# Value product of an attention step: three rounded products in the seventh slot instead of one float32 product in the third

### What does this kernel compute?

```python
# attention: x is layer-normalised first
q_c = hidden @ Wq_c.T + bq_c                      # 192 wide
q   = q_c @ Wq_up.T + bq_up                       # 32 heads of 128 + 64
kv  = hidden @ Wkv_c.T + bkv_c                    # 64 (shared latent) + 64 (rope part)
k_nope, v = split(kv[..., :64] @ Wkv_up.T + bkv_up)
attn = softmax(q @ concat(k_nope, kv[..., 64:]).T / sqrt(192))
out  = sum over heads of (attn @ v) @ Wo.T + bo
x = x + layernorm(out)
# feed-forward: weights are quantised to NF4 and back, in blocks of 64
h = silu(ln(x) @ dq(w1).T) * (ln(x) @ dq(w2).T)
x = x + layernorm(h @ dq(w3).T)
```

### What does the change do?

The value product in the steps takes `wv_now` and `ctx` split in `hi` and `lo` (`values_split`), in slot 6 (slot 7 in the last step), and writes bank 6 instead of bank 7. ScalarE rounds `ctx` at the end of slot 2 and the value weights of the next step at the end of slot 7; VectorE takes both low parts in slot 3, and its addition to `osum` moves from slot 3 to slot 7, behind the row maximum. TensorE's query product in slot 0 now waits for the addition of the step before; its latent product waits for `ctx` to be written instead of for the addition. Two more steps are written out ahead of TensorE's loop. The last two pairs keep the float32 product.

```diff
--- before.py
+++ after.py
@@ -139,6 +139,9 @@
         ("eps2", [P, 1], F32), ("fence2", [P, 1], F32), ("root2", [P, 2], F32),
     ])
     put(weights_at, [
+        ("ctx_hi", [P, S], F32R), ("ctx_lo", [P, S], F32R), ("wv_hi", [P, VD], F32R), ("wv_lo", [P, VD], F32R),
+    ])
+    put(weights_at, [
         ("w1_hi", [P, HT, FP], F32R), ("w1_lo", [P, HT, FP], F32R),
         ("w2_hi", [P, HT, FP], F32R), ("w2_lo", [P, HT, FP], F32R),
         ("w3_hi", [P, FT, H], F32R), ("w3_lo", [P, FT, H], F32R),
@@ -212,6 +215,7 @@
             sem(n) for n in ("score_psum", "max_done", "exp_done", "rcp_done"))
         inv_stored, inv_loaded = ([sem(f"{n}{u}") for u in range(2)] for n in ("inv_stored", "inv_loaded"))
         probt_psum, probt_done = sem("probt_psum"), sem("probt_done")
+        wv_hi_done, wv_split, ctx_hi_done, ctx_split = (sem(n) for n in ("wv_hi_done", "wv_split", "ctx_hi_done", "ctx_split"))
         ctx_psum, ctx_done, o_psum, o_added = sem("ctx_psum"), sem("ctx_done"), sem("o_psum"), sem("o_added")
 
         dq_loaded, dq3_loaded = sem("dq_loaded"), sem("dq3_loaded")
@@ -503,15 +507,19 @@
                 if j == 0:
                     pe.wait_ge(probt_done, 8 * n + 8)
                     pe.wait_ge(c_loaded[u], 8 * (n - u) + 16)
-                    if isinstance(n, int) and n == NP - 1:
-                        pe.wait_ge(ctx_done, n)
-                    else:
-                        after(pe, o_added, n)
+                    after(pe, ctx_done, n)
                 for s in range(2):
                     last = pe.matmul(bank(7)[s * C:(s + 1) * C, :], m["c_now"][:, u, j, :],
                                      m["prob_t"][:, u, s, j, :], start=(j == 0), stop=(j == TB - 1))
                 if j == TB - 1:
                     last.then_inc(ctx_psum, 1)
+
+            def values_split(n):
+
+                pe.wait_ge(wv_split, n + 1)
+                pe.wait_ge(ctx_split, n + 1)
+                three(bank(6), (m["wv_hi"][:, :], m["wv_lo"][:, :]),
+                      (m["ctx_hi"][:, :], m["ctx_lo"][:, :])).then_inc(o_psum, 1)
 
             def values(n, u, o):
 
@@ -562,9 +570,9 @@
                         for j in range(TB):
                             attend(n - 1, 1 - u, j)
                     if tau == 0:
+                        if not (isinstance(n, int) and n < 3):
+                            pe.wait_ge(o_added, n - 2)
                         queries(n, 1, u)
-                    if tau == 2 and not (isinstance(n, int) and n < 2):
-                        values(n - 2, u, bank(7))
                     if tau == 3 and not last:
                         queries(n + 1, 0, 1 - u)
                     if last and 3 <= tau < 3 + TB:
@@ -572,6 +580,12 @@
                             pe.wait_ge(q_split, 2 * NP)
                             pe.wait_ge(ffn_consts, 32)
                         project(0, tau - 3, bank(6))
+                    if tau == (7 if last else 6) and not (isinstance(n, int) and n < 2):
+                        if last:
+                            pe.wait_ge(y_done, TB)
+                        else:
+                            pe.wait_ge(q_split, 2 * n + 3)
+                        values_split(n - 2)
 
             pe.wait_ge(ident_in, 16)
             for t in range(TB):
@@ -583,8 +597,9 @@
             for b in range(B):
                 prelude(b)
             step(0, 0, first=True)
-            step(1, 1)
-            with pe.Fori(1, NP // 2 - 1) as i:
+            for n in range(1, 4):
+                step(n, n % 2)
+            with pe.Fori(2, NP // 2 - 1) as i:
                 for u in range(2):
                     step(2 * i + u, u)
             step(NP - 2, 0)
@@ -595,7 +610,7 @@
             turn_weights(0, 1)
             pe.wait_ge(probt_done, 8 * NP - 1)
             turn_weights(0, 2)
-            pe.wait_ge(y_done, TB)
+            pe.wait_ge(o_added, NP - 2)
             values(NP - 2, 0, bank(6))
             for j in range(TB):
                 attend(NP - 1, 1, j)
@@ -794,6 +809,16 @@
                 act.activation(m["prob_t"][:, u, s, :, t * P:(t + 1) * P],
                                bank(4 + tau % 2).rearrange("p (j q) -> p j q", j=TB), ACT.Copy).then_inc(probt_done, 1)
 
+            def value_weights_hi(n, u):
+
+                act.wait_ge(wv_loaded[u], 8 * (n - u) + 16)
+                after(act, o_psum, n)
+                split_hi(m["wv_hi"][:, :], m["wv_now"][:, u, :]).then_inc(wv_hi_done, 1)
+
+            def context_hi(n, u):
+                act.wait_ge(ctx_done, n + 1)
+                split_hi(m["ctx_hi"][:, :], m["ctx"][:, u, :]).then_inc(ctx_hi_done, 1)
+
             def sum_of_heads(b):
                 after(act, y_psum, TB * b)
                 act.activation(m["o_now"][:, :], m["osum"][:, bass.ds(b * S, S)], ACT.Identity,
@@ -819,6 +844,10 @@
                         sum_of_heads(0)
                     if tau == 4 and not last:
                         queries_hi(2 * n + 2, 0, 1 - u)
+                    if tau == 2 and not (isinstance(n, int) and n < 2):
+                        context_hi(n - 2, u)
+                    if tau == 7 and not first and not last:
+                        value_weights_hi(n - 1, 1 - u)
 
             step(0, 0, first=True)
             step(1, 1)
@@ -1132,6 +1161,15 @@
                                   bank(7).rearrange("p (t q) -> p t q", t=TB),
                                   m["inv_sum"][:, u, :].rearrange("p (q t) -> p t q", t=TB), ALU.mult).then_inc(ctx_done, 1)
 
+            def value_weights_lo(n, u):
+
+                dve.wait_ge(wv_hi_done, n + 1)
+                split_lo(m["wv_lo"][:, :], m["wv_now"][:, u, :], m["wv_hi"][:, :]).then_inc(wv_split, 1)
+
+            def context_lo(n, u):
+                dve.wait_ge(ctx_hi_done, n + 1)
+                split_lo(m["ctx_lo"][:, :], m["ctx"][:, u, :], m["ctx_hi"][:, :]).then_inc(ctx_split, 1)
+
             def add_output(n, product):
 
                 dve.wait_ge(o_psum, n + 1)
@@ -1236,8 +1274,10 @@
                         chunk_guard(c, u)
                     if tau == 3:
                         if not early:
-                            add_output(n - 2, bank(7))
+                            value_weights_lo(n - 2, u)
                         chunk_reciprocal(c)
+                        if not early:
+                            context_lo(n - 2, u)
                     if last and tau == 3:
                         dve.memset(m["eps2"][:, :], EPS).then_inc(dve_consts, 1)
                         dve.wait_ge(ffn_consts, 32)
@@ -1251,6 +1291,8 @@
                             queries_lo(2 * n + 2, 0, 1 - u)
                     if last and tau >= 5:
                         row_moments(0, tau - 5)
+                    if tau == 7 and not early:
+                        add_output(n - 2, bank(6))
                     for i in ADDS_AT.get(tau, ()):
                         add_level(c, u, i)
 
```

### Where does the old version spend its time?

One profiled execution on the slowest core, in us unless ns is written; L12 is line 12 of the kernel. 1 busy time (PEld: TensorE's weight loads), 2 busy tenths in 40 slices (PEclk: granted clock), 3 DMA queues, 4 the chain that ended last, 5 costly groups with the idle time before them and its releaser, 6 DMA issues.

```text
span 1531.3 us, 29373 instructions
## 1 busy us (share of the span) xinstructions
PE 1495.2 (98%) x7572; PEld 1089.7 (71%) x7572; DVE 1186.9 (78%) x3014; ACT 859.0 (56%) x1951; POOL 450.1 (29%) x580
## 2 busy tenths in 40 slices
PE   7989999999999999999999999999889999999997
PEld 6866676766767667676676776767558888878886
DVE  7778999989989899899998999989867643444413
ACT  4566676776767767667676676766632432222211
POOL 0033443444434444344443444434300000000000
PEclk9999999999999999999999999999989999999999
DMA  8733223232232322323323222232332210010000
GB/s 295 259 93 97 67 71 92 65 92 71 71 93 65 86 78 70 94 65 78 86 66 97 66 79 84 65 93 71 97 102 77 77 56 1 0 55 0 28 1 27
DMA packets 109937, 119.78 MB, mean 78 GB/s; under 512 B 36944, under 2 KB 79824, under 8 KB 109904
## 3 DMA queue, kind: packets, MB, share of 16 engines
q1 hardware_dynamic: 109616, 118.58, 27.5%
q10 hardware_dynamic: 288, 0.79, 0.2%
HBM read 97.30 MB, written 21.95 MB: 78 GB/s over the span
## 4 chain that ended last, share of the span: by engine, by line
PE 93%; DVE 3%; DMA 1%; SPq 1%; ACT 1%; issue 0%; DVEq 0%
PE banks L408 17%; PE banks L410 16%; PE banks L409 16%; PE banks L511 14%; PE banks L497 14%; PE banks L520 3%; PE banks L489 2%; PE banks L486 2%; PE banks L488 2%; PE banks L490 2%; PE banks L487 2%; PE banks L542 1%; PE banks L532 1%; DMA x_all<-x_dram 1%; PE banks L429 1%; DMA wr_in<-wq_ropeT_dram 0%
## 5 line engine op out<-in xcount | busy, mean ns | idle before, releaser
L794 ACT ACTIVATE prob_t<-banks 128x512 f32<-128x512 f32 x512 | 305.7, 598 | 243.4 <-PE banks L497 243.3
L1227 DVE TENSOR_REDUCE negmax<-banks 128x1 f32<-128x512 f32 x512 | 348.9, 687 | 71.1 <-PE banks L410 65.6
L813 ACT ACTIVATE prob<-banks,negmax 128x512 f32<-128x512 f32 x512 | 352.8, 689 | 81.9 <-DVE negmax L1227 36.6
L912 POOL TENSOR_TENSOR w_neg<-below,w_neg 128x256 f32<-128x256 f32 x384 | 316.1, 823 | 129.2 <-DVE w_pos L1018 97.0
L497 PE MATMUL banks<-ident,prob 128*128 128x128 f32 x2048 | 306.2, 272 | 2.7 <-ACT prob_t L794 2.7
L497 PEld LDWEIGHTS banks<-ident,prob 128*128 128x128 f32 x2048 | 254.8, 140 | 70.1 <-ACT prob L813 3.0
L408 PE MATMUL banks<-kv_lo,qe_hi 128*128 (+1 forms) x512 | 256.2, 500 | 1.1 <-DVE qe_lo L967 1.1
L511 PE MATMUL banks<-prob_t,c_now 128*64 128x512 f32 x1024 | 233.8, 599 | 0.0
L410 PE MATMUL banks<-kv_hi,qe_hi 128*128 (+1 forms) x512 | 201.0, 393 | 0.0
L409 PE MATMUL banks<-kv_hi,qe_lo 128*128 (+1 forms) x512 | 200.7, 392 | 0.0
L912 POOL TENSOR_TENSOR w_neg<-below,minus 128x256 f32<-128x256 f32 x64 | 47.4, 741 | 506.3 <-DVE above L1008 506.3
(11 more groups left out here) (134 smaller groups left out, 2189.5 us busy)
## 6 DMA issues: line engine op xcount, KB each, us to landing
m_now<-m_rows SPq DMA_DIRECT2D x64, 512.0 KB, 3.4
inv_sum<-inv_row SPq DMA_DIRECT2D x128, 128.0 KB, 3.1
m_rows<-m_st SPq DMA_DIRECT2D x16, 512.0 KB, 4.0
w_in<-w_ffn_dram SPq DMA_DIRECT2D x64, 128.0 KB, 2.9
c_now<-c_rows SPq DMA_DIRECT2D x64, 128.0 KB, 4.0
dq<-w_out SPq DMA_DIRECT2D x64, 128.0 KB, 2.6
dq_in<-dq SPq DMA_DIRECT2D x22, 256.0 KB, 2.8
wn_in<-wq_nope_dram SPq DMA_DIRECT2D x16, 256.0 KB, 4.2
```

The lines of the kernel that those rows point to most:

```text
L794: act.activation(m["prob_t"][:, u, s, :, t * P:(t + 1) * P], bank(4 + tau % 2).rearrange("p (j q) -> p j q", j=TB), ACT.Copy).then_inc(pro ...
L813: act.activation(m["prob"][:, tau, :], bank(tau % 4), ACT.Exp, bias=m["negmax"][:, tau:tau + 1], accum_out=m["rowsum"][:, u, tau:tau + 1]) ...
L912: pool.tensor_tensor(m["w_neg"][:, :], m["below"][:, i, :], m["minus1"][:, :] if i == 0 else m["w_neg"][:, :], ALU.add).then_inc(pool_step, 1)
L1227: dve.tensor_reduce(m["negmax"][:, tau:tau + 1], bank(tau % 4), AX_X, ALU.max, negate=True).then_inc(max_done, 1)
```

### What were the times without the change?

| what | value |
|---|---|
| device time, median of 3 runs | 1534.05 us |
| the profiled execution: its own time / its span | 1533.12 / 1531.3 us |
| TensorE busy (matmul) | 1495.2 us, 98% |
| VectorE busy | 1186.9 us, 78% |
| ScalarE busy | 859.0 us, 56% |
| GpSimd busy | 450.1 us, 29% |
| chain that ended last, share on TensorE | 93% |
| value product, L520: passes, median of one | 128, 594 ns |
| VectorE idle before the row maxima, L1227 (512 of them) | 71.1 us, of it 65.6 us ended by TensorE |
| mean granted TensorE clock | 0.992 of full speed |

### What was expected?

TensorE paced the 16.0 us steps; after the change VectorE's round of 16.2 to 16.4 us would, handed on by the guard. At 0.35 us over some 62 steps, +22 us gave 1556 us, range 1536 to 1578.

### Faster or slower?

Change in run time: +1.7%.

The changed kernel takes 1559.98 us, median of four runs (1558.77 to 1563.23), against 1532.77 us before in the same rounds: ratio 1.0174, 95% interval 1.0154 to 1.0193. It is slower by 27 us.

The account below looks back on a forecast made before the run.

Parts of the forecast that it names:

- TensorE would gain 0.16 us a step, 10 us in all: TensorE's attention steps: dropping the float32 value product saves about 0.85 us, three rounded products add about 0.69 us.
- VectorE would need 1.3 us more and have about 1 us: VectorE's steps: subtractions and stall of 1.3 us against 0.93 to 1.1 us idle make its round 16.2 to 16.4 us.
- the wait for the rounding: VectorE's first subtraction: ScalarE's rounding queues behind the third slot's exponential, ready near 709.5, a stall of some 0.5 us.
- The guard: Next step's query product waits for the output addition: up to 1 us per step absorbs the 0.16 saved; VectorE's round remains.
- The price, 0.35 us a step over 62 steps, +22 us: Attention steps: VectorE's longer round, taken as 0.35 us a step over some 62 steps, adds 22 us.
- The way to the other side: Attention steps: rounding ready in time, VectorE's round below TensorE's, guard free, 10 us saved: 1524 us; chance of faster 0.10.
- The 1556 us: Whole kernel: predicted time, range 1536 to 1578 us, with chance 0.77 of slower.

### Why was the prediction right, and the term that it missed?

The kernel became slower by 27 us because a step of the attention grew from 16.00 to 16.36 us and the stretch behind the last row maximum from 423.8 to 429.4 us. The main cause is the time at which ScalarE rounds the context: VectorE, which had about 1.1 us of idle time in a step, got 0.8 us of subtractions and stood still for 0.56 us ahead of one of them, so its round became longer than TensorE's. With the rounding alone moved one slot earlier, 15 of the 27 us were gone.

- **TensorE would gain 0.16 us a step, 10 us in all.** Right. Three rounded products start 0.23 us apart (713.81, 714.04, and the next product at 714.27), and their slot took 1.83 us (713.14 to 714.97) where that of the float32 one took 1.98 (705.83 to 707.81). With the rounding a slot earlier, the addition ahead of the eighth row maximum and the loads of the feed-forward weights ahead of that of the value weights, a step took 15.86 us, 0.14 less than before, and the kernel 1524.64 us against 1533.77.
- **VectorE would need 1.3 us more and have about 1 us.** Right. The 128x512 subtraction took 0.69 us and held the engine 0.61 us (706.93 to 707.54), the 128x128 one 0.20 (706.00 to 706.20), and the wait for the rounding, forecast at some 0.5 us, was 0.56 us. With the rounding moved one slot earlier the wait was gone and the kernel took 1545.15 us: 15 us back from one moved instruction.
- **The guard (the query product waits for the addition of the step before) would hand this to TensorE for up to 1 us a step, and VectorE's round would be what remains.** Right for the kernel as changed, with a wait of 0.48 us ahead of the query weights in one step of the trace. With the addition moved ahead of the eighth maximum TensorE no longer waited at the guard, but 0.50 us at another place, and the time stayed (1561.42 us). But the guard is also a limit of its own, a loop of about 16.1 us: query product, row maxima, addition, and the query product again. With the float32 product kept and only its place and guard changed, a step took 16.14 us, though VectorE stood idle 1.24 us ahead of its fifth maximum; the kernel took 1546.64 us, 12 us more than before, of which 5.1 lie behind the last row maximum in its trace. The forecast named the wait and did not work out that loop.
- **The price, 0.35 us a step over 62 steps, +22 us.** Right for the steps: 0.36 us each, and 19.7 us from the first row maximum to the last. The sum lacked a term: nothing was counted behind the last step, where 5.6 us were lost. The value product's completion also frees the buffer of its weights; the sync engine's next load waits for that, and the first loads of the feed-forward weights queue behind it. They were issued 14.9 us after the store ahead of them instead of 1.2, and TensorE stood 2.56 and 0.87 us ahead of its transposes; the float32 product behind these waits ran at a granted clock of 0.50 of full speed and took 1.91 us instead of 1.02. With those loads put ahead, the tail was 424.1 us and the kernel took 1554.58 us, 5.4 us less.
- **The way to the other side** (rounding in time, no cost from the guard, 1524 us) did not happen in this kernel, but it is what the three moves together make of it: 1524.64 us.

The 1556 us came 4 us short of the measured 1560: the missing term of 5.6 us is about that size.

By moves, from 1560 us: rounding one slot earlier -15, addition ahead of the maximum -16 on top of that (and nothing alone), load order -4 on top of both (-5 alone). Together that is -35 us: the 27 us that were lost and most of the 10 us that the three products promise.

### What carries over to other kernels?

When work goes to an engine with idle time, add the wait for its input to its duration, and look where in that engine's queue the wait falls: here the same subtraction was free when its operand was rounded one slot earlier. When an instruction is moved, follow every semaphore that it raises: this one freed a PSUM bank, closed a new loop of about 16.1 us, and freed a buffer whose reload held up an unrelated load in an in-order queue. If two limits lie close together, taking away the shorter one shows nothing; only both together, or the longer one first, show what each is worth.

### What did the runs show of the hardware?

Three rounded products (float32r) of 128x512 issue every 0.23 us at a granted clock of 1.00 of full speed (the mean from 300 to 1100 us), the first behind float32 transposes 0.32 us ahead of the second (713.49 to 713.81). A float32 product of the same size is two passes, recorded as 1.02 us, and lengthens its slot by 0.85 us: before the change that slot took 1.98 us (705.83 to 707.81), the one ahead of it, at 704.70, 1.13. At a granted clock of 0.50, behind waits of 3.43 us, the same two passes took 1.91 us. ScalarE rounded 128x512 from SBUF in 0.62 us and 128x128 in 0.32 us, so a quarter of the elements still costs half of the time.
